# Moving the last pair's division and the split of the first mix weights across a stage boundary

## The chip, the cores and the metric

The kernel runs on one core of a Trainium2 chip. The metric is device time in microseconds (us) of one execution: the median of the runs, which lie from 1552.79 to 1553.43 us.

## The reference, cut to what matters

A graph layer and a linear attention over the same rows are added to x, and a mixture of experts to the result. All is in float32, T = 1250 rows of C = 768.

```python
# xn = layernorm(x);  x1 = x + gnn(xn) + mix(xn);  out = x1 + ffn(layernorm(x1))
# mix: 12 heads of 64; q', k' are random features (256 per head)
d_inv = 1.0 / einsum('bhnm,bhm->bhn', q_prime, k_prime.sum(-2))
context = einsum('bhnm,bhnd->bhmd', k_prime, v)
out = einsum('bhnm,bhmd,bhn->bhnd', q_prime, context, d_inv)   # the division
return out.transpose(...).reshape(B, N, C) @ w_proj.T          # the mix product
```

## The kernel before, in words

The program is a sequence of stages. Each is a block in which every engine (PE, ACT, DVE, POOL, SP) runs a list of its own, written out by hand, and which ends with a barrier of all engines. Data pass between engines by counting semaphores. Float32 products are made of three: each operand is split into a high part (ACT copies it into a rounded type) and a low part (DVE subtracts), and `three_products` adds high x high, high x low and low x high in PSUM (lines 102 to 104).

Two stages matter here, `queries` and `mix`.

**`queries`.** Heads are taken in pairs, so there are HP = 6 pairs, and rows in NT = 10 blocks of TP = 125, 60 slots in all (SLOTS). Every engine runs `slot(s)` for each s; a step that belongs to slot g runs at s = g + its lag. In each slot PE makes features, DVE their maximum, ACT the exponentials, PE transposes them, and every two slots PE multiplies them by the pair's context; ACT copies that output (`o_f`, L1489) and SP stores it to `att_raw` in DRAM (L1391). Each head's output has the divisor as one more row. When a pair's five chunks are stored, its division begins, once per pair: SP loads the divisors of both heads (L1401), DVE inverts them (L1554), SP stores them to `inverse` (L1408) and waits for that store; then it loads the numerators into `upper` (L1414) and the inverses, broadcast to 64 partitions a head, into `lower` (L1416). POOL multiplies (L1440), ACT takes the high part (L1496), DVE the low part (L1559), into `att_hi` and `att_lo`, which hold a plane of 1250 columns per pair. The lags of these steps are 15, 16, 22 and 26, so the last pair's run after the slots themselves have ended. Near the end of the slots SP also issues the load of the first mix weights into `staging` (L1385, slot 55).

**`mix`.** It multiplies the attention rows by the projection weights, 768 x 768, taken as two column halves h of 384. SP loads the second half into `raw_u` (L1649), the gate's weights (L1650) and, as buffers come free, the first expert's weights (L1651 to L1655). ACT and DVE split the two halves (L1725, L1758). PE then goes through the row blocks: for each i both halves, n = 2i + h, with 6 pairs k of three products each, into PSUM bank n % 4; from n = 4 on it waits until DVE has added the bank to x1 (L1770). DVE then makes the row block's norm (L1773 to L1785; ACT takes a root between, L1735). Two row blocks later PE transposes the normed rows (`logits`, L1676) and multiplies those of the block before by the gate (L1692); ACT copies the transposed rows out of PSUM (L1743). The buffer `room` holds the queries' operands, `att_hi` and the split weights at different times.

## Time and profile before

| | |
|---|---|
| median of 3 runs | 1553.4 us |
| the profiled execution | 1554.46 us |
| its span | 1552.7 us |
| mean granted clock of PE | 0.939 |
| PE busy | 1341.0 us (86%) |
| DVE busy | 818.1 us (53%) |
| ACT busy | 624.9 us (40%) |
| POOL busy | 544.0 us (35%) |

The span runs from the first to the last recorded instruction; the execution's time has 1.8 us more around it. Busy time of PE is modelled from pipelined products, so that successive rows may overlap; their starts are the better measure. A timeline row gives the start, the duration, the engine, the line and operation, the tile written and those read, and in brackets how long the engine had been idle before and what released it. Rows of "SPq" are issues of transfers, not the transfers themselves.

### The profile page before, as it was taken

Reading aid. Unit: us, or ns where it says so; the run is one execution under the profiler, and the core shown is the slowest. Engines: PE = TensorE matmul, PEld = TensorE weight load, DVE = VectorE, ACT = ScalarE, POOL = GpSimd, SP = SyncE. Lnnn points to the kernel's source line nnn. Section 1 sums busy time; section 2 is a strip of 40 time slices with the busy share of each in tenths; the row PEclk is TensorE's granted clock in tenths of the full one; section 3 lists DMA queues with packets and bytes.
Section 4 is the critical chain, followed back from the end, with each engine's and each line's share of the span. In section 5 each row is a group of like instructions: output and inputs, shape, how many; then the busy total and the mean of one; then the engine's idle time right before and its main releaser. Section 6 shows DMA issues by size and latency. Waiting matters only on the chain. (4 is left out here: it accounts for less than half of the span.)

```text
span 1552.7 us, 24863 instructions
## 1 busy us (share of the span) xinstructions
PE 1341.0 (86%) x8828; PEld 1267.8 (82%) x8828; DVE 818.1 (53%) x1508; ACT 624.9 (40%) x1222; POOL 544.0 (35%) x378
## 2 busy tenths in 40 slices
PE   6999979993488859979984598999998999999993
PEld 6899967883466649978874597999998999999993
DVE  7870018872599973227874455233234555555641
ACT  3222137760588840117774123212023444444430
POOL 0037768785000006011211000107002666666753
PEclk9999988996699979989997799999999999999997
DMA  5533333223200030002534511102235777878763
GB/s 206 231 129 96 110 82 68 55 65 122 116 1 0 1 122 1 0 34 54 132 89 110 179 51 62 63 1 70 87 109 193 235 234 232 246 239 243 237 161 59
DMA packets 58937, 175.63 MB, mean 113 GB/s; under 512 B 27751, under 2 KB 34461, under 8 KB 49643
## 3 DMA queue, kind: packets, MB, share of 16 engines
q1 hardware_dynamic: 44299, 135.86, 26.0%
q0 software_dynamic: 14560, 38.69, 10.8%
q8 instruction: 54, 0.88, 0.2%
q14 instruction: 24, 0.20, 0.0%
HBM read 128.75 MB, written 45.57 MB: 112 GB/s over the span
## 5 line engine op out<-in xcount | busy, mean ns | idle before, releaser
L102 PE MATMUL bank<-room 128*128 128x256 f32 (+2 forms) x1092 | 316.4, 290 | 33.4 <-DVE mix_lo L1758 28.0
L103 PE MATMUL bank<-att_lo,room 128*128 128x256 f32 (+1 forms) x972 | 274.4, 282 | 0.0
L102 PEld LDWEIGHTS bank<-room 128*128 128x128 f32 (+1 forms) x1092 | 207.8, 190 | 34.6 <-DVE mix_lo L1758 28.7
L116 POOL DMA_INDIRECT edges<-set_pair,set_row x160 | 208.8, 1305 | 55.6 <-issue 46.5
L103 PEld LDWEIGHTS bank<-att_lo,room 128*128 128x128 f32 x972 | 185.2, 191 | 0.0
L2001 POOL TENSOR_TENSOR lo_d<-raw_d,room 128x2304 fp32r<-128x2304 f32 x19 | 109.5, 5764 | 160.9 <-ACT room L2152 160.9
L104 PE MATMUL bank<-room,lo_g 128*128 128x256 f32 (+1 forms) x486 | 137.8, 283 | 0.0
L104 PE MATMUL bank<-room,lo_u 128*128 128x256 f32 (+1 forms) x486 | 136.6, 281 | 0.0
L102 PE MATMUL bank<-room,unit_h_hi 128*128 128x384 f32 (+1 forms) x324 | 115.6, 357 | 13.2 <-POOL lo_d L2001 8.1
L104 PE MATMUL bank<-room,unit_h_lo 128*128 128x384 f32 (+1 forms) x324 | 110.8, 342 | 0.0
L103 PE MATMUL bank<-lo_d,unit_h_hi 128*128 128x384 f32 (+1 forms) x324 | 110.8, 342 | 0.0
L2208 DVE TENSOR_TENSOR lo_g<-staging,room 128x2304 fp32r<-128x2304 f32 x19 | 57.0, 3000 | 100.8 <-ACT room L2152 100.8
L2018 POOL DMA_INDIRECT out<-x,targets x34 | 82.3, 2421 | 39.1 <-DVE x L2251 19.0
L104 PEld LDWEIGHTS bank<-room,lo_g 128*128 128x128 f32 x486 | 92.6, 191 | 0.0
L104 PEld LDWEIGHTS bank<-room,lo_u 128*128 128x128 f32 x486 | 91.4, 188 | 0.0
L806 PE MATMUL bank<-x 128*125 128x418 bf16 x288 | 66.6, 365 | 24.5 <-DVE x L708 24.5
L2172 ACT ACTIVATE unit_h_hi<-h_f 128x768 fp32r<-128x768 f32 (+1 forms) x27 | 22.7, 842 | 158.9 <-PE bank L104 152.4
L806 PEld LDWEIGHTS bank<-x 128*125 128x125 bf16 x288 | 40.1, 139 | 49.4 <-DVE adj L722 17.6
L102 PEld LDWEIGHTS bank<-room,unit_h_hi 128*128 128x128 f32 (+1 forms) x324 | 62.2, 192 | 18.0 <-DVE x L2251 9.0
L102 PE MATMUL bank<-gnn_hi,room 128*125 128x384 f32 x120 | 44.3, 369 | 37.0 <-DVE gnn_lo L697 37.0
L102 PE MATMUL bank<-room,w_hi 128*128 128x418 f32 (+1 forms) x216 | 76.1, 352 | 0.0
L104 PE MATMUL bank<-room,w_lo 128*128 128x418 f32 (+1 forms) x216 | 75.9, 351 | 0.0
(317 smaller groups left out, 3586.4 us busy)
## 6 DMA issues: line engine op xcount, KB each, us to landing
raw_d<-in_experts SPq DMA_DIRECT2D x19, 1152.0 KB, 5.2
staging<-in_experts SPq DMA_DIRECT2D x19, 1152.0 KB, 6.6
raw_u<-in_experts SPq DMA_DIRECT2D x19, 1152.0 KB, 6.5
xn<-room SPq DMA_DIRECT2D x2, 3750.0 KB, 14.9
qk<-stage SPq DMA_DIRECT2D x4, 1875.0 KB
room<-xn POOLq DMA_DIRECT2D x2, 3750.0 KB, 16.4
staging<-in_w_pieces SPq DMA_DIRECT2D x6, 1152.0 KB, 7.8
att_raw<-o_f SPq DMA_DIRECT2D x30, 128.9 KB
```

The lines of the kernel that those rows point to most:

```text
L102: pe.matmul(out, a_hi, b_hi, start=(k == 0), stop=False)
L103: pe.matmul(out, a_hi, b_lo, start=False, stop=False)
L104: return pe.matmul(out, a_lo, b_hi, start=False, stop=(k == n - 1))
L116: pool.indirect_dma_start(m["edges"], bass.IndirectOffsetOnAxis(ap=row[:, u:u + 1], axis=0), pair[:, u, :], None).then_inc(m["scattered"][ ...
L806: pe.matmul(banks[v][0:TP, 0:CH], hot_src[q][:], hot_dst[q][:], start=(u == 0), stop=(u == U - 1)).then_inc(hot_used, 1)
L2001: pool.tensor_tensor(w_lo["d"][:], raw["d"][:], f32(w_hi["d"][:]), ALU.subtract).then_inc(lo_r["d"], 1)
L2018: pool.indirect_dma_start(m["out"], bass.IndirectOffsetOnAxis(ap=targets[at][:, u:u + 1], axis=0), y_f[UB * at + u][:], None, compute_op=A ...
L2172: act.activation(h_hi[:, 0:3 * nt], h_f[:, 0:3 * nt], ACT.Copy).then_inc(h_hi_r, 1)
L2208: dve.tensor_tensor(w_lo[w][:], raw[w][:], f32(w_hi[w][:]), ALU.subtract).then_inc(lo_r[w], 1)
```

## The change

It does four things.

1. The last pair's division leaves `queries`: `drive` ends ten slots earlier, and `divides` replaces `live` for its steps, so that only five pairs are divided there.
2. In its place, at the end of `queries`, ACT and DVE split the first half of the mix weights, in two pieces of 1152 columns. The low part lies in `room` now.
3. In `mix`, SP first loads the last pair's divisors and numerators, then the second weights, stores the inverses when DVE has made them, loads them broadcast, and then goes on to the gate's and the experts' weights. DVE multiplies (no longer POOL) in pieces of 500 and 750 columns, and ACT and DVE split these. The buffers are those of `raw_d` and `ctx`.
4. PE makes the first weights' half for the first four row blocks without the last pair (60 products), waits for its first 500 columns, adds it (12 products), then makes the second half of these four blocks, and goes on block by block. DVE adds in the same order.

```diff
             m["att_lo"] = keep("att_lo", [P, HP, T], F32R, mid)
+            m["divisors"] = keep("divisors", [TP, 2, NT], F32, mid)
             queries(nc, m)
...
+        w_hi_r, w_lo_r = sem("m_w_hi"), sem("m_w_lo")
+        m["last_pair"] = o_stored, d_in, inverted, d_out, parts_in, divided, a_hi_r, a_lo_r
+        m["mix_weights"] = w_hi_r, w_lo_r
+        w_hi, w_lo = [m["room"][:, i * KB * HC:(i + 1) * KB * HC] for i in (0, 2)]
+        WHOLE = [slice(0, KB // 2 * HC), slice(KB // 2 * HC, KB * HC)]
         block = ctx.enter_context(nc.Block())
 
         def drive(slot):
-            for s in range(SLOTS + N_LAG - NT + 1):
+            for s in range(SLOTS + N_LAG - 2 * NT + 1):
                 slot(s)
 
         def live(s, lag=0):
 
             return 0 <= s - lag < SLOTS
+
+        def divides(s, lag):
+
+            return 0 <= s - lag < SLOTS - NT and (s - lag) % NT == 0
...
-                if live(s, D_LAG) and (s - D_LAG) % NT == 0:
+                if divides(s, D_LAG):
...
+            act.wait_ge(product, SLOTS)
+            act.wait_ge(m["staged"], 32)
+            for half in WHOLE:
+                act.activation(w_hi[:, half], m["staging"][:, half], ACT.Copy).then_inc(w_hi_r, 1)
...
+            for h, half in enumerate(WHOLE):
+                dve.wait_ge(w_hi_r, h + 1)
+                dve.tensor_tensor(w_lo[:, half], m["staging"][:, half], f32(w_hi[:, half]), ALU.subtract
+                                  ).then_inc(w_lo_r, 1)
...
-        w_lo = [keep(f"mix_lo{i}", [P, KB, HC], F32R, ctx) for i in range(2)]
+        w_lo = [m["room"][:, 2 * KB * HC:3 * KB * HC].rearrange("p (k c) -> p k c", k=KB),
+                keep("mix_lo1", [P, KB, HC], F32R, ctx)]
+        upper, lower = m["raw_d"][:, 0:T], m["ctx"][:].rearrange("p h b d -> p (h b d)")[:, 0:T]
+        divisors = m["divisors"]
+        FIRST = 4
+        ORDER = [(i, h) for h in range(2) for i in range(FIRST)] + [(i, h) for i in range(FIRST, NT) for h in range(2)]
+        PIECES = [slice(0, FIRST * TP), slice(FIRST * TP, T)]
...
+            chunks = HP * NT // 2
+            for v, done in enumerate(o_stored):
+                sp.wait_ge(done, 16 * len(range(v, chunks, len(o_stored))))
+            for j in range(2):
+                h = 2 * (HP - 1) + j
+                sp.dma_start(divisors[:, j, :], m["att_raw"][h, D, :].rearrange("(p c) -> p c", p=TP)).then_inc(d_in, 16)
+            for j in range(2):
+                h = 2 * (HP - 1) + j
+                sp.dma_start(upper[j * D:(j + 1) * D, :], m["att_raw"][h, 0:D, :]).then_inc(parts_in, 16)
             sp.dma_start(raw[1], a["w_pieces"][9].rearrange("p (k c) -> p k c", k=KB)).then_inc(w_loaded, 16)
+            sp.wait_ge(inverted, HP)
+            for j in range(2):
+                h = 2 * (HP - 1) + j
+                sp.dma_start(m["inverse"][h, :].rearrange("(p c) -> p c", p=TP), divisors[:, j, :]).then_inc(d_out, 16)
+            sp.wait_ge(d_out, 32 * HP)
+            for j in range(2):
+                h = 2 * (HP - 1) + j
+                sp.dma_start(lower[j * D:(j + 1) * D, :], m["inverse"][h:h + 1, :].broadcast_to([D, T])
+                             ).then_inc(parts_in, 16)
             sp.dma_start(gate[:].rearrange("p k e -> p (k e)"), a["gate_t"]).then_inc(gate_loaded, 16)
+            sp.dma_start(m["staging"][:], a["experts"][0, NE]).then_inc(m["staged"], 16)
+            sp.wait_ge(lo_r, 3)
+            sp.dma_start(m["raw_u"][:], a["experts"][1, NE]).then_inc(m["u_loaded"], 16)
+            sp.wait_ge(a_lo_r, 1 + HP - 1 + 2)
             sp.dma_start(m["raw_d"][:], a["experts"][2, NE]).then_inc(m["d_loaded"], 16)
-            sp.wait_ge(lo_r, 1)
-            sp.dma_start(m["staging"][:], a["experts"][0, NE]).then_inc(m["staged"], 16)
-            sp.wait_ge(lo_r, 2)
-            sp.dma_start(m["raw_u"][:], a["experts"][1, NE]).then_inc(m["u_loaded"], 16)
             for i in range(NT):
...
-            for i in range(NT + L_LAG):
-                if i < NT:
-                    for h in range(2):
-                        n = 2 * i + h
-                        if i == 0:
-                            pe.wait_ge(lo_r, h + 1)
-                        if n >= 4:
-                            pe.wait_ge(added, n - 3)
-                        for k in range(HP):
-                            done = three_products(
-                                pe, banks[n % 4][0:TP, 0:HC], m["att_hi"][:, k, i * TP:(i + 1) * TP],
-                                m["att_lo"][:, k, i * TP:(i + 1) * TP], w_hi[h][:, k, :], w_lo[h][:, k, :], k, HP)
-                        done.then_inc(product, 1)
-                if i >= L_LAG:
+            def products(n, ks):
+                i, h = ORDER[n]
+                for k in ks:
+                    done = three_products(
+                        pe, banks[n % 4][0:TP, 0:HC], m["att_hi"][:, k, i * TP:(i + 1) * TP],
+                        m["att_lo"][:, k, i * TP:(i + 1) * TP], w_hi[h][:, k, :], w_lo[h][:, k, :], k, HP)
+                if ks[-1] == HP - 1:
+                    done.then_inc(product, 1)
+
+            pe.wait_ge(lo_r, 2)
+            for n in range(FIRST):
+                products(n, range(HP - 1))
+            pe.wait_ge(a_lo_r, 1 + HP - 1 + 1)
+            for n in range(FIRST):
+                products(n, [HP - 1])
+            for n in range(FIRST, 2 * NT):
+                i, h = ORDER[n]
+                if n == FIRST:
+                    pe.wait_ge(lo_r, 3)
+                if n == 2 * FIRST:
+                    pe.wait_ge(a_lo_r, 1 + HP - 1 + 2)
+                pe.wait_ge(added, n - 3)
+                products(n, range(HP))
+                if h and i >= L_LAG:
                     logits(i - L_LAG)
+            for i in range(NT - L_LAG, NT):
+                logits(i)
...
-            for n in range(2):
-                act.wait_ge(w_loaded if n else m["staged"], 16 if n else 32)
-                act.activation(w_hi[n][:], raw[n], ACT.Copy).then_inc(hi_r, 1)
+            act.wait_ge(w_loaded, 16)
+            act.activation(w_hi[1], raw[1], ACT.Copy).then_inc(hi_r, 1)
+            for c, cols in enumerate(PIECES):
+                act.wait_ge(divided, HP - 1 + c + 1)
+                act.activation(m["att_hi"][:, HP - 1, cols], upper[:, cols], ACT.Copy).then_inc(a_hi_r, 1)
...
-            for n in range(2):
-                dve.wait_ge(hi_r, n + 1)
-                dve.tensor_tensor(w_lo[n][:], raw[n], f32(w_hi[n][:]), ALU.subtract).then_inc(lo_r, 1)
+            dve.wait_ge(d_in, 32 * HP)
+            dve.reciprocal(divisors[:], divisors[:]).then_inc(inverted, 1)
+            dve.wait_ge(hi_r, 3)
+            dve.tensor_tensor(w_lo[1][:], raw[1], f32(w_hi[1]), ALU.subtract).then_inc(lo_r, 1)
+            dve.wait_ge(parts_in, 64 * HP)
+            for cols in PIECES:
+                dve.tensor_tensor(upper[:, cols], upper[:, cols], lower[:, cols], ALU.mult).then_inc(divided, 1)
+            for c, cols in enumerate(PIECES):
+                dve.wait_ge(a_hi_r, HP - 1 + c + 1)
+                dve.tensor_tensor(m["att_lo"][:, HP - 1, cols], upper[:, cols], f32(m["att_hi"][:, HP - 1, cols]),
+                                  ALU.subtract).then_inc(a_lo_r, 1)
...
-            for i in range(NT):
-                for h in range(2):
-                    dve.wait_ge(product, 2 * i + h + 1)
-                    at = x1[:, i, h * HC:(h + 1) * HC]
-                    dve.tensor_tensor(at, at, banks[(2 * i + h) % 4][0:TP, 0:HC], ALU.add).then_inc(added, 1)
-                dve.wait_ge(added, 2 * i + 2)
+            for n, (i, side) in enumerate(ORDER):
+                dve.wait_ge(product, n + 1)
+                at = x1[:, i, side * HC:(side + 1) * HC]
+                dve.tensor_tensor(at, at, banks[n % 4][0:TP, 0:HC], ALU.add).then_inc(added, 1)
+                if side == 0:
+                    continue
+                dve.wait_ge(added, n + 1)
```

On SP the last pair's transfers stand behind the branch into the mix stage (L1647 before, L1675 now), with the second weights between them. First the end of SP's list in `queries` and the start of it in `mix`, before:

```order
L1391 DMA att_raw<-o_f 66x2x250 [waits o_copied] x5
L1401 DMA divisors<-att_raw 125x10 [waits o_stored0,o_stored1,o_stored2]
L1401 DMA divisors<-att_raw 125x10
L1408 DMA inverse<-divisors 125x10 [waits inverted]
L1408 DMA inverse<-divisors 125x10
L1414 DMA upper<-att_raw 64x1250 [waits divisors_out,att_lo_r]
L1416 DMA lower<-inverse 64x1250
L1414 DMA upper<-att_raw 64x1250
L1416 DMA lower<-inverse 64x1250
L1337 UNCONDITIONAL_BRANCH
L1647 UNCONDITIONAL_BRANCH [waits barrier_Pool_Activation_PE_DVE_SP_release]
L1649 DMA raw_u<-in_w_pieces 128x2304
```

Now (`raw_d` is the numerators' buffer, `ctx` that of the broadcast inverses):

```order
L1401 DMA att_raw<-o_f 66x2x250 [waits o_copied] x5
L1338 UNCONDITIONAL_BRANCH
L1675 UNCONDITIONAL_BRANCH [waits barrier_Pool_Activation_PE_DVE_SP_release]
L1682 DMA divisors<-att_raw 125x10 [waits o_stored2,o_stored1,o_stored0]
L1682 DMA divisors<-att_raw 125x10
L1685 DMA raw_d<-att_raw 64x1250 x2
L1686 DMA raw_u<-in_w_pieces 128x2304
L1690 DMA inverse<-divisors 125x10 [waits inverted]
L1690 DMA inverse<-divisors 125x10
L1694 DMA ctx<-inverse 64x1250 [waits divisors_out]
L1694 DMA ctx<-inverse 64x1250
L1696 DMA gate<-in_gate_t 128x48
```

The numerators and the second weights are issued ahead of the inverses; the broadcast loads stand alone behind the wait for them.

On DVE, the same place before (the fifth pair's low part, the last pair's two steps, the branch, the weights):

```order
L1559 TENSOR_TENSOR att_lo<-upper,room 128x1250
L1554 RECIPROCAL divisors<-divisors 125x20
L1559 TENSOR_TENSOR att_lo<-upper,room 128x1250
L1337 UNCONDITIONAL_BRANCH
L1753 UNCONDITIONAL_BRANCH
L1758 TENSOR_TENSOR mix_lo<-staging,room 128x2304
L1758 TENSOR_TENSOR mix_lo<-raw_u,room 128x2304
L1770 TENSOR_TENSOR x<-x,bank 125x384 x2
```

Now:

```order
L1574 TENSOR_TENSOR att_lo<-upper,room 128x1250
L1584 TENSOR_TENSOR room<-staging,room 128x1152 x2
L1338 UNCONDITIONAL_BRANCH
L1814 UNCONDITIONAL_BRANCH
L1818 RECIPROCAL divisors<-divisors 125x20
L1820 TENSOR_TENSOR mix_lo<-raw_u,room 128x2304
L1823 TENSOR_TENSOR raw_d<-raw_d,ctx 128x500
L1823 TENSOR_TENSOR raw_d<-raw_d,ctx 128x750
L1826 TENSOR_TENSOR att_lo<-raw_d,room 128x500
L1826 TENSOR_TENSOR att_lo<-raw_d,room 128x750
L1838 TENSOR_TENSOR x<-x,bank 125x384 x5
```

The first weights' low part stands ahead of the branch, the second weights' low part ahead of the multiplication, and five additions come before the first norm, where it was two.

## Rows read from the trace of the kernel before

**Rows 1.** Timeline of PE, 836 to 892 us: start us, us, engine line op tiles [idle before <-releaser]

```profile
838.92 0.45 PE L102 MATMUL bank<-f_hi,c_hi 128*66 128x250 f32 x1 [3.40 <-ACT o_f L1489]
...
869.42 0.68 PE L102 MATMUL bank<-room 128*125 128x384 f32 x1 [27.76 <-DVE mix_lo L1758]
...
872.47 0.41 PE L102 MATMUL bank<-room 128*125 128x384 f32 x1
...
878.32 0.34 PE L102 MATMUL bank<-room 128*125 128x384 f32 x1
...
888.17 0.34 PE L104 MATMUL bank<-room,att_lo 128*125 128x384 f32 x1
```

**Rows 2.** Timeline of ACT, 836 to 870 us

```profile
838.19 0.58 ACT L1489 ACTIVATE o_f<-bank 66x500 f32<-66x500 f32 x1 [3.90 <-DMA att_raw<-o_f]
...
842.18 1.23 ACT L1496 ACTIVATE room<-upper 128x1250 fp32r<-128x1250 f32 x1
...
864.65 2.12 ACT L1725 ACTIVATE room<-staging 128x2304 fp32r<-128x2304 f32 x1 [1.80 <-PEq L1337]
...
869.75 2.12 ACT L1725 ACTIVATE room<-raw_u 128x2304 fp32r<-128x2304 f32 x1 [2.98 <-DMA raw_u<-in_w_pieces]
```

**Rows 3.** Timeline of DVE, 836 to 870 us

```profile
843.44 1.46 DVE L1559 TENSOR_TENSOR att_lo<-upper,room 128x1250 fp32r<-128x1250 f32 x1 [8.44 <-ACT room L1496]
...
846.49 0.28 DVE L1554 RECIPROCAL divisors<-divisors 125x20 f32<-125x20 f32 x1 [1.58 <-DMA divisors<-att_raw]
...
862.89 1.46 DVE L1559 TENSOR_TENSOR att_lo<-upper,room 128x1250 fp32r<-128x1250 f32 x1 [16.12 <-ACT room L1496]
...
866.81 2.56 DVE L1758 TENSOR_TENSOR mix_lo<-staging,room 128x2304 fp32r<-128x2304 f32 x1 [2.46 <-ACT room L1725]
```

**Rows 4.** Timeline of POOL, 840 to 900 us

```profile
858.76 2.82 POOL L1440 TENSOR_TENSOR upper<-upper,lower 128x1250 f32<-128x1250 f32 x1 [18.14 <-DMA lower<-inverse]
```

**Rows 5.** Timeline of SP's queue, 820 to 900 us (issues)

```profile
826.85 0.64 SPq L1408 DMA_DIRECT2D inverse<-divisors  x2
...
828.77 0.45 SPq L1414 DMA_DIRECT2D upper<-att_raw  x1
...
831.26 11.39 SPq L1391 DMA_DIRECT2D att_raw<-o_f  x5
...
844.50 0.65 SPq L1401 DMA_DIRECT2D divisors<-att_raw  x2
...
846.87 0.87 SPq L1408 DMA_DIRECT2D inverse<-divisors  x2
...
850.37 0.46 SPq L1414 DMA_DIRECT2D upper<-att_raw  x1
...
864.62 0.36 SPq L1649 DMA_DIRECT2D raw_u<-in_w_pieces  x1
```

**Rows 6.** DMA rate from 844 to 864 us, 40 slices of 0.5 us

```profile
GB/s 2 0 5 12 3 0 0 10 8 0 18 1 0 0 0 140 140 390 210 220 210 210 260 220 210 210 130 10 0 0 0 0 0 0 0 0 0 0 0 0
```

**Rows 7.** Windows: PE, PEld, DVE, ACT, POOL busy, granted clock, DMA share, GB/s

```profile
841.30:869.40 28.10, 0.36 (x2) 0.00 (x0) 5.76 (x4) 5.08 (x4) 2.82 (x1) 0.50 0.37 98
966.00:972.00 6.00, 5.88 (x29) 5.88 (x30) 2.54 (x2) 0.00 (x0) 0.00 (x0) 0.53 0.80 304
```

**Rows 8.** Timeline of PE, 897 to 903 us: logits, next product

```profile
897.38 0.80 PE L1676 MATMUL bank<-ident,xn_rows 125*128 125x125 f32 x6
...
899.50 0.44 PE L102 MATMUL bank<-room 128*125 128x384 f32 x1
```

**Rows 9.** Timeline of DVE, 877 to 882 us: two row blocks

```profile
877.99 0.55 DVE L1770 TENSOR_TENSOR x<-x,bank 125x384 f32<-125x384 f32 x1 [3.06 <-PE bank L104]
...
881.86 0.54 DVE L1770 TENSOR_TENSOR x<-x,bank 125x384 f32<-125x384 f32 x1
```

**Rows 10.** Timeline of ACT, 880 to 894 us: root, copies

```profile
880.06 0.20 ACT L1735 ACTIVATE rstd<-spread 125x1 f32<-125x1 f32 x1 [6.89 <-DVE spread L1777]
...
892.82 0.84 ACT L1743 ACTIVATE xn_t<-bank 128x375 f32<-128x375 f32 x2
```

More of the change, by code:

```diff
@@ L1352, in queries @@
         lower = keep("lower", [P, T], F32, ctx)
-        divisors = keep("divisors", [TP, 2, NT], F32, ctx)
+        divisors = m["divisors"]
         F_BANKS, T_BANKS = banks[0:FR], banks[FR:FR + TR]
@@ L1402, in slot @@
                             "j (p c) -> (j p) c", p=TP)).then_inc(d_in, 16)
-                if live(s, D_LAG + 1) and (s - D_LAG - 1) % NT == 0:
+                if divides(s, D_LAG + 1):
                     n = (s - D_LAG - 1) // NT
@@ L1436, in slot @@
                     load(n + 2, n % 2)
-                if live(s, M_LAG) and (s - M_LAG) % NT == 0:
+                if divides(s, M_LAG):
                     n = (s - M_LAG) // NT
@@ L1492, in slot @@
                     high(s // NT + 1, s % NT - 5)
-                if live(s, N_LAG) and (s - N_LAG) % NT == 0:
+                if divides(s, N_LAG):
                     n = (s - N_LAG) // NT
@@ L1550, in slot @@
                         read_diag(s // NT + 1)
-                if live(s, D_LAG + 2) and (s - D_LAG - 2) % NT == 0:
+                if divides(s, D_LAG + 2):
                     n = (s - D_LAG - 2) // NT
@@ L1554, in slot @@
                     dve.reciprocal(divisors[:], divisors[:]).then_inc(inverted, 1)
-                if live(s, N_LAG) and (s - N_LAG) % NT == 0:
+                if divides(s, N_LAG):
                     n = (s - N_LAG) // NT
@@ L1626, in mix @@
         w_hi = [m["room"][:, i * KB * HC:(i + 1) * KB * HC].rearrange("p (k c) -> p k c", k=KB) for i in range(2)]
-        w_lo = [keep(f"mix_lo{i}", [P, KB, HC], F32R, ctx) for i in range(2)]
+        w_lo = [m["room"][:, 2 * KB * HC:3 * KB * HC].rearrange("p (k c) -> p k c", k=KB),
+                keep("mix_lo1", [P, KB, HC], F32R, ctx)]
+        upper, lower = m["raw_d"][:, 0:T], m["ctx"][:].rearrange("p h b d -> p (h b d)")[:, 0:T]
+        divisors = m["divisors"]
+        FIRST = 4
+        ORDER = [(i, h) for h in range(2) for i in range(FIRST)] + [(i, h) for i in range(FIRST, NT) for h in range(2)]
+        PIECES = [slice(0, FIRST * TP), slice(FIRST * TP, T)]
         stats = keep("stats2", [TP, NT, 2, 6], F32, ctx)
@@ L1636, in mix @@
         l_t = [keep(f"l_t{i}", [NE, TP], F32, ctx) for i in range(2)]
-        w_loaded, hi_r, lo_r, product = sem("m_w_loaded"), sem("m_w_hi"), sem("m_w_lo"), sem("m_product")
+        w_loaded, product = sem("m_w_loaded"), sem("m_product")
+        hi_r, lo_r = m["mix_weights"]
+        o_stored, d_in, inverted, d_out, parts_in, divided, a_hi_r, a_lo_r = m["last_pair"]
         added, var_r, sd_r = sem("m_added"), sem("m_var"), sem("m_sd")
```

## Prediction

> **What bounds the kernel now.** I read the timeline of PE first, because PE is busy 86% of the span and any pause of its own is lost time. At 838.92 it issues the last output products of the queries' stage, and it takes up again only at 869.42, after 27.76 us of pause that a DVE instruction ends [rows 1]. What fills the pause is read from the other engines, in order of time. ACT takes the fifth pair's high half at 842.18 [rows 2], DVE its low half at 843.44, done at 844.90 [rows 3]. Then comes the last pair's division, a chain of small steps: divisors back at 844.50, reciprocal at 846.49, inverse out at 846.87, the four wide loads from 850.37 [rows 3, 5], product on POOL from 858.76 to 861.58 [rows 4], split done on DVE at 862.89 + 1.46 = 864.35 [rows 3]. SP's first issue in the mix stage stands at 864.62 [rows 5], so a change of stage costs 0.27 us. Then ACT (2.12 us from 864.65) and DVE (2.56 us from 866.81) split the first mix weights [rows 2, 3], and PE starts. The pause is thus two chains end to end, 19.5 us of division and 5 us of weights, and the first mix products need only the second one, if they leave the last pair out.
>
> **The queries' tail.** Up to 844.90 nothing moves. ACT's two new halves are each half of a 2.12 us copy: from 843.41 (842.18 + 1.23) to 845.5 [rows 2]. DVE takes its halves behind the fifth pair's split: from 844.90, half of 2.56 us each plus some 0.05 of start, to 847.5 [rows 3]. Removed from the tail is the division. With 0.27 us for the change of stage the mix starts at 847.8 instead of 864.6. It waits on no load: the staging load was issued far earlier, and ACT did not wait on it in the trace before (its 1.80 us ahead of 864.65 is the barrier [rows 2]). PE then needs only the two weight halves and starts at 847.9, **21.5 us earlier** than 869.42.
>
> **The first 60 products.** Four row blocks, five pairs, three products. The engine is cold: the pause has a granted clock of 0.50, 1.2 GHz [rows 7], and nine products from 869.42 to 872.47 took 0.34 us each, against (888.17 - 878.32) / 56 = 0.176 us warm [rows 1]. So 9 x 0.34 + 51 x 0.176 = 12.0 us, and they end at 859.9.
>
> **The last pair, now under them.** SP issues at 847.8 two divisor loads (0.65 us), two loads of the raw halves (0.45 to 0.6 each) and the second weights (0.36) [rows 5], and is free at 850.0. The divisors took 2.0 us from 844.50 to 846.49 [rows 3, 5]: reciprocal at 849.9, inverse issued at 850.3. Here is the term I had to choose. Before, this small store had an empty queue and took 1.9 us to the next issue (826.85 to 828.77), once 3.5 (846.87 to 850.37) [rows 5]. Now 1.28/2 = 0.64 MB of raw halves and 1.18 MB of weights are queued ahead of it. The nearest row is the store of o_f issued at 831.26, right behind such a block of 1.28 MB [rows 5]: ACT was held 3.90 us for it, until 838.19 [rows 2], 6.9 us after its issue. So I take SP's queue as first in, first out. The wide halves moved from 851.5 to 857.5, twelve slices that sum to 1.28 MB, that is 3.0 us for two of the four, 1.1 us behind the first issue [rows 5, 6]. The weights took 5.1 us from 864.62 to 869.75 [rows 2, 5], of which about 3 is data. Raw halves from 849.6 to 852.6, weights to 855.5, inverse landed 0.8 later (1.9 less the 1.1 of start): 856.3. Then the two broadcast loads: 1.1 start, 3.0 data, and 1.2 from the last data (857.5) to the instruction that waited (858.76) [rows 4, 6]: 861.6.
> The Trainium skill, page "DMA: Bandwidth & Descriptors", section "Issuing engines are not separate DMA queues", says that DMAs from different engines interleave on the same 16 engines. If that held inside SP's own queue too, the inverse would land near 852.3 and the broadcast loads near 858.5, and the sum would gain only 0.8 us more, for the reason that follows.
> On DVE the reciprocal is followed by the second weights' low half. It needs the weights (856.1) and ACT's 2.12 us (858.2), and is done 2.56 us later, at 860.8. Only behind it stands the multiplication, so 860.8 is the floor, whatever the parts do. With the parts at 861.6: 500 columns at 1.46/1250 us each [rows 3] are 0.6, 750 are 0.9, then the low half of the first piece 0.6, while ACT's copy lies beside the second multiplication. With 0.1 for handing over, PE may go on at **863.8**. It has then stood 3.9 us.
>
> **From there on.** After a pause of 3.40 us PE had come back with 0.45 us for a 250-column product at 838.92 [rows 1] and the low clock of that stretch [rows 7]; I take it as cold again. The last pair's 12 products: 9 x 0.34 + 3 x 0.176 = 3.6, to 867.4. Three second halves, 54 x 0.176 = 9.5, to 876.9; the first transposes 0.8 [rows 8], to 877.7; the fourth, 3.2, to 880.9. Now DVE is late: four second halves in a row each bring a whole norm. A row block costs it 3.87 us (877.99 to 881.86) [rows 9], against 3.2 us of products. Starting at 870.7, two blocks end at 878.4, the third's variance is there 2.07 us later (877.99 to ACT's root at 880.06 [rows 9, 10]), at 880.5, and ACT, which takes root and copies in that order, hands the transposed rows over 1.0 us after that (the pair of copies takes 0.84 [rows 10]): 881.5. PE waits 0.6 us, and its transposes and logits take 2.1 us (897.38 to 899.50) [rows 8]: the ninth half's products start at 883.6, where they started at 899.50. Behind that point both kernels do the same on every engine: two halves and one set of logits per row block on PE, 8.4 us by these figures, against DVE's 3.87 and one more addition and one low half.
>
> Costed at nothing: POOL's multiplication (2.82 us), gone; the gate load moved behind the broadcasts, first read near 881 and landed near 863; the three expert loads, issued by 865 and first read at the stage's end. Without that cover, a load like the weights' costs its 5.1 us [rows 5].
>
> **Sum.** 21.5 earlier, less the 3.9 of the new pause, less 1.5 for the second cold start (9 x 0.164), less 0.6 for the transposes, plus 0.4 that the stretch from 869.42 to 899.50 held beyond its work (30.1 against 9 x 0.34 + 135 x 0.176 + 0.8 + 2.1 = 29.7): 899.50 - 883.6 = **15.9 us**. The profiled execution took 1554.46 with a span of 1552.7 and would take 1538.6, span 1536.8. Against the median of the runs, 1553.4, which lies 1.1 below it, this is **1537.5 us**. Differences below 0.2% (3 us) can't be told from none here.
>
> **Rivals.**
> 1. *The pause is short and the clock holds (0.2).* If the parts come by 860.8 (an inverse that is not held up by the weights), PE goes on at 863.0; if the first products also end late, since a cold stretch can last longer (the window 966 to 972 has a clock of 0.53 [rows 7]), the pause is near 2 us and the 1.5 us of cold start falls away. Gain 15.9 + 0.8 + 1.5 = 18.2: 1535.2. For it: DVE's floor is near the forecast anyway. Against it: the store that took 6.9 us.
> 2. *The pair comes later (0.2).* The inverse may take the 3.5 us that it took once, the broadcast loads may share the engines with the expert load queued behind them, the mix stage may lag at its start. Each is 1 to 2 us, all together 4: 1541.5. PE's pause takes the whole of it.
> 3. *Nothing is gained (0.03).* The split weights might not lie in the tail or the products might wait for the pair all the same. The order of instructions speaks against it: DVE's halves stand ahead of the stage's branch.
> 4. *Slower: PE stays at the low clock (0.02).* Place: from 863.8. The 300 products left (less 9 already counted) at 0.34 instead of 0.176 would cost 291 x 0.164 = 47.7 us: 1585. It decides from about 97 more cold products, some 33 us, on. Against it: PE got its clock back within 3.05 us at 869.42 [rows 1] and within 6 at 966 [rows 7]. The Trainium skill, page "TensorE: Matmul & The Clock Gate", section "Seeing it yourself", reports a clock stuck low for more than 50 us; by that figure, as an estimate, some 150 products would run cold and the time be 1562. No row of this trace shows such a stretch under steady work.
>
> **Numbers.** The forecast has 0.55, and its neighbours 1 and 2 hold most of the rest. The range, 1533.5 to 1542.0, goes a little beyond rival 1 (floor of DVE, no transposes' wait and a fast second start: 1.7 more) and takes in rival 2. Over 3 us faster: 0.95; within: 0.03; slower: 0.02.
>
> **What would show it.** PE's first mix product near 848; sixty products, then a pause of about 4 us ended by DVE's low half of the first 500 columns near 863.8; a cold restart; the inverse store's landing behind the second weights, with the broadcasts issued near 856; a wait of some 0.6 us at the second transposes; the same rows per row block afterwards. I am wrong if the broadcasts are issued by 853 (no queueing), if the queries' tail ends much after 847.8, or if the ninth half starts outside 880 to 888.

## The result, and the profile after

| | before | changed |
|---|---|---|
| median of 4 runs | 1553.1 us | 1536.31 us |
| lowest, highest | 1552.40, 1553.43 | 1535.41, 1538.17 |
| span of the profiled execution | 1552.7 us | 1534.6 us |
| granted clock, mean of the execution | 0.939 | 0.941 |

The ratio is 0.9894, with a 95% interval from 0.9877 to 0.9911: faster by 16.8 us, where 15.9 us and 1537.5 us were forecast.

To compare kernels, this part of the document measures a **stretch**: from ACT's high half of the fifth pair (842.18 before [rows 2]), the last step that no variant moves, to the first product of the ninth half (899.50 before [rows 8]). Before, it is 57.32 us. "Into the stretch" counts from its start. In the changed kernel the stretch starts at 838.62. First PE's timeline in the changed kernel, which answers to [rows 1, 8]:

```profile
835.36 0.45 PE L102 MATMUL bank<-f_hi,c_hi 128*66 128x250 f32 x1 [2.66 <-ACT o_f L1499]
...
844.21 0.65 PE L102 MATMUL bank<-room 128*125 128x384 f32 x1 [6.11 <-PEq L1338]
...
848.50 0.52 PE L103 MATMUL bank<-room 128*125 128x384 f32 x1
...
861.57 0.68 PE L102 MATMUL bank<-room 128*125 128x384 f32 x1 [4.41 <-DVE att_lo L1826]
...
880.02 0.83 PE L1722 MATMUL bank<-ident,xn_rows 125*128 125x125 f32 x6 [0.82 <-ACT xn_t L1804]
880.78 1.46 PE L1738 MATMUL bank<-xn_t,gate 128*8 128x125 f32 x12
882.17 0.44 PE L102 MATMUL bank<-room 128*125 128x384 f32 x1
```

The stretch ends at 882.17, so it is 43.55 us long, 13.8 us less than before. PE's mix starts 5.59 us into it, where it was 27.24. The sixty products run until 857.16 (861.57 less the pause of 4.41). The row at 848.50 is the 14th and last slow one of the first run of products. After the pause comes a second cold start, and the second transposes wait 0.82 us for ACT. Before there was one pause of 27.76 us, which began 0.5 us ahead of the stretch.

SP's queue in the changed kernel, against [rows 5]:

```profile
844.24 0.65 SPq L1682 DMA_DIRECT2D divisors<-att_raw  x2
844.93 1.09 SPq L1685 DMA_DIRECT2D raw_d<-att_raw  x2
846.39 0.36 SPq L1686 DMA_DIRECT2D raw_u<-in_w_pieces  x1
846.81 0.69 SPq L1690 DMA_DIRECT2D inverse<-divisors  x2
854.14 1.09 SPq L1694 DMA_DIRECT2D ctx<-inverse  x2
```

From the first inverse store to the broadcast loads, 7.33 us pass. Before it was 3.50 in this place (3.07 to 3.50 in the four profiles of that kernel, with nothing large queued) and 1.92 a pair earlier. ACT in the changed kernel, against [rows 2]:

```profile
838.62 1.23 ACT L1506 ACTIVATE room<-upper 128x1250 fp32r<-128x1250 f32 x1
839.76 2.20 ACT L1516 ACTIVATE room<-staging 128x1152 fp32r<-128x1152 f32 x2
853.59 2.13 ACT L1782 ACTIVATE room<-raw_u 128x2304 fp32r<-128x2304 f32 x1 [11.62 <-DMA raw_u<-in_w_pieces]
```

DVE in the changed kernel, against [rows 3] and, for the multiplication, [rows 4]:

```profile
841.27 2.62 DVE L1584 TENSOR_TENSOR room<-staging,room 128x1152 fp32r<-128x1152 f32 x2
846.26 0.28 DVE L1818 RECIPROCAL divisors<-divisors 125x20 f32<-125x20 f32 x1 [2.37 <-DMA divisors<-att_raw]
855.75 2.56 DVE L1820 TENSOR_TENSOR mix_lo<-raw_u,room 128x2304 fp32r<-128x2304 f32 x1 [9.21 <-ACT room L1782]
859.39 1.53 DVE L1823 TENSOR_TENSOR raw_d<-raw_d,ctx 128x500 f32<-128x500 f32 x2 [1.09 <-DMA ctx<-inverse]
860.84 0.67 DVE L1826 TENSOR_TENSOR att_lo<-raw_d,room 128x500 fp32r<-128x500 f32 x1
```

ACT's and DVE's rows together show the order of the chain: the second weights are there for ACT at 853.59, DVE is done with them at 855.75 + 2.56 = 858.31, and only 1.09 us later do the broadcast inverses let the multiplication begin. The transfers from 844 to 864 us, in slices of 0.5 us, changed kernel, against [rows 6]:

```profile
GB/s 0 0 9 11 150 130 340 220 230 279 188 147 221 479 350 461 313 159 9 0 0 0 70 220 310 220 260 200 303 281 276 498 350 516 350 461 406 369 479 369
```

Data move without a break from 846.0 to 853.0: these are the raw halves and the weights, 1.82 MB. Then come three slices in which no data move: the inverse's landing, the next issue (854.14) and the start of its data. The windows about the pause, with columns as in [rows 7]:

```profile
854.00:857.00 3.00, 3.00 (x18) 2.83 (x16) 1.25 (x1) 1.71 (x1) 0.00 (x0) 1.00 0.51 137
...
857.00:860.00 3.00, 0.16 (x1) 0.00 (x0) 1.91 (x3) 0.00 (x0) 0.00 (x0) 0.86 1.05 303
...
860.00:863.60 3.60, 2.03 (x6) 2.03 (x7) 3.01 (x5) 2.73 (x3) 0.00 (x0) 0.50 0.99 415
...
863.60:867.00 3.40, 3.40 (x15) 3.40 (x15) 1.66 (x3) 0.00 (x0) 0.00 (x0) 0.65 0.97 361
```

The granted clock is 1.00 before the pause, falls in it, is 0.50 in the window in which PE takes up again, and 0.65 in the next.

### The profile page after: what moved, and what is told of

The parts are those of the page before. It is cut to its first block and busy times, and to the rows that moved or that the text cites. A ratio compares the mean times of both kernels' runs of the same rounds, so it can differ in the third digit from the quotient of the medians.

```text
span 1534.6 us, 24867 instructions
## 1 busy us (share of the span) xinstructions
PE 1343.8 (88%) x8828; PEld 1271.3 (83%) x8828; DVE 831.1 (54%) x1512; ACT 624.6 (41%) x1224; POOL 540.3 (35%) x377
## 5 line engine op out<-in xcount | busy, mean ns | idle before, releaser
L102 PE MATMUL bank<-room 128*128 128x256 f32 (+2 forms) x1092 | 317.4, 291 | 15.9 <-PEq L1338 6.1
L116 POOL DMA_INDIRECT edges<-set_pair,set_row x160 | 204.8, 1280 | 55.6 <-issue 46.5
L2278 DVE TENSOR_TENSOR lo_g<-staging,room 128x2304 fp32r<-128x2304 f32 x19 | 69.3, 3646 | 99.9 <-ACT room L2222 99.9
L2088 POOL DMA_INDIRECT out<-x,targets x34 | 78.2, 2301 | 42.9 <-DVE x L2321 16.6
L709 DVE TENSOR_SCALAR x<-x 128x418 bf16<-128x418 int16 x288 | 76.0, 326 | 0.0
## 6 DMA issues: line engine op xcount, KB each, us to landing
room<-xn POOLq DMA_DIRECT2D x2, 3750.0 KB, 16.2
```

The lines of the kernel that those rows point to most:

```text
L102: pe.matmul(out, a_hi, b_hi, start=(k == 0), stop=False)
L116: pool.indirect_dma_start(m["edges"], bass.IndirectOffsetOnAxis(ap=row[:, u:u + 1], axis=0), pair[:, u, :], None).then_inc(m["scattered"][ ...
L709: dve.tensor_scalar(hot_dst[q][:], iota[:], table[:, bass.ds(col, 1), 1], None, ALU.is_equal).then_inc(hot_ready, 1)
L2088: pool.indirect_dma_start(m["out"], bass.IndirectOffsetOnAxis(ap=targets[at][:, u:u + 1], axis=0), y_f[UB * at + u][:], None, compute_op=A ...
L2278: dve.tensor_tensor(w_lo[w][:], raw[w][:], f32(w_hi[w][:]), ALU.subtract).then_inc(lo_r[w], 1)
```

## Experiments

Six variants were run, and both kernels again. All the profiles show scatter of 1 to 3 us in the stages ahead of the changed code, so each variant is read by its stretch, and its time stands beside it.

### Both kernels again

The kernel before, unchanged, with 10 runs:

> The kernel before, unchanged, once more with a profile. The stretch from ACT's high half of the fifth pair to the ninth half's first product was 57.32 us, the graph stage's first weights (ACT gnn_hi) began at 398.41, and 443.77 us lay between that and the fifth pair's high half. In the five profiles with the change or a variant of it, gnn_hi began at 395.44 to 397.54 and the second distance was 443.09 to 445.10. Theory (the 3 us by which the changed kernel was ahead before the changed code begins are scatter of the stages ahead, not an effect of the change): the stretch is again 57.3 within 0.3, the two marks move by 1 us or more. Rival (the moved buffer or the longer program speeds the stages ahead): gnn_hi again at 398.4 within 0.3.

Median 1551.59 us, ratio to the kernel before 0.9992 (0.9983 to 1.0002). Stretch 56.95; gnn_hi began at 398.69, 443.24 us ahead of the stretch. The stretch repeats within 0.4 us, a little more than the 0.3 that were expected. The mark did not move by the 1 us that the theory asked for, so the rival stood.

The changed kernel, unchanged, with 4 runs beside the same 23 runs of before (median 1552.55, 1549.41 to 1555.74):

> The changed kernel, unchanged, once more, on the chip of the other three. Theory: stretch 43.5 within 0.3 again; time 13.8 us below before in the mean, with 1 to 2 us of scatter from the stages ahead, so 1537 to 1540 against 1553. Rival: 16.8 us below before again (1536.3), so that some 3 us of the gain lie outside the stretch.

Median 1538.15 us, ratio 0.9908 (0.9893 to 0.9923), 14.4 us faster. The time is in the expected range; the stretch, 44.62, is outside the 0.3 us. The broadcast loads were issued 15.80 us into the stretch and not 15.52, and PE went on at 23.33 instead of 22.95. That is 0.4 us of the 1.07. The other 0.7 are clock: behind the pause 17 products were slow where it had been 13. The first run of products had 9 slow ones instead of 14 and ended 0.7 us earlier, but that only made the pause longer (5.47 us). The row that ends the pause, in PE's timeline of this run:

```profile
864.08 0.68 PE L102 MATMUL bank<-room 128*125 128x384 f32 x1 [5.47 <-DVE att_lo L1826]
```

gnn_hi began at 396.32.

To settle the marks ahead, three more profiles were taken of unchanged kernels:

> The kernel before, a third profile. Both profiles of it began the graph stage's first weights (ACT gnn_hi) at 398.41 and 398.69, all seven of kernels with the change or a part of it at 395.44 to 397.54. Theory (scatter of the stages ahead): this one falls below 398 or one of the changed ones above it. Rival (a steady 1 to 2 us of the stages ahead comes with the change): 398.4 to 398.7 again.

> As the third profile of the kernel before: gnn_hi below 398 if it is scatter, 398.4 to 398.7 if it is steady; the stretch 57.1 within 0.4 either way.

> The changed kernel, a third profile. Stretches so far 43.55 and 44.62, with a pause of 4.41 and 5.47 us. Theory: stretch between 43 and 45, with the whole difference in when the broadcast loads land. gnn_hi anywhere from 395 to 399 if that is scatter, 395.4 to 396.5 if it is steady.

The third profile of before has gnn_hi at 397.54 and a stretch of 57.86, the fourth 399.15 and 56.94. ACT's timeline, third profile of before:

```profile
397.54 2.12 ACT L745 ACTIVATE gnn_hi<-staging 128x2304 fp32r<-128x2304 f32 x1 [31.67 <-PEq L942]
```

The third profile of the changed kernel has it at 396.88, and a stretch of 43.47, with the pause read from PE's timeline:

```profile
845.12 0.66 PE L102 MATMUL bank<-room 128*125 128x384 f32 x1 [6.11 <-PEq L1338]
...
862.22 0.68 PE L102 MATMUL bank<-room 128*125 128x384 f32 x1 [4.11 <-DVE att_lo L1826]
```

In this third profile PE went on at 22.68, and 14 products behind the pause were slow. So it does not hold that the whole difference lies in when the broadcast loads land: from PE's second start to the end of the stretch the three profiles have 20.60, 21.29 and 20.79 us.

The mean stretch is thus 57.27 us before (57.32, 56.95, 57.86, 56.94) and 43.88 after (43.55, 44.62, 43.47): **13.4 us** are the change's own. The mean of the four and three spans is 1551.5 and 1535.3, 16.2 apart. The start of gnn_hi accounts for 2.2 us of the rest (398.45 against 396.21 in the mean), although no instruction ahead of it was altered; 0.5 lies between it and the stretch and 0.1 behind. Neither theory came out whole. The mark scatters by 1.6 us within one kernel, and one profile of before lies as low as the highest of the variants (397.54 in both), so there is scatter; but the kernels with the change lie lower on the whole (396.21 against 398.45), and why is open. The place of the divisors' buffer, which the change moves, hardly explains it: the variant with the tail split alone, below, leaves that buffer where it was and has gnn_hi at 396.64.

### The second part undone: the weights split in the mix stage

The two loops behind `drive(slot)` in `queries` are taken out, and these lines added in `mix`, for ACT, DVE and SP in this order:

```diff
+            act.wait_ge(m["staged"], 32)
+            for half in WHOLE:
+                act.activation(flat_hi[:, half], m["staging"][:, half], ACT.Copy).then_inc(hi_r, 1)
             act.wait_ge(w_loaded, 16)
...
             dve.reciprocal(divisors[:], divisors[:]).then_inc(inverted, 1)
+            for h, half in enumerate(WHOLE):
+                dve.wait_ge(hi_r, h + 1)
+                dve.tensor_tensor(flat_lo[:, half], m["staging"][:, half], f32(flat_hi[:, half]), ALU.subtract
+                                  ).then_inc(lo_r, 1)
...
+            sp.wait_ge(lo_r, 2)
             sp.dma_start(m["staging"][:], a["experts"][0, NE]).then_inc(m["staged"], 16)
```

> The change with its second part undone: the first weights are split at the start of the mix stage again (two halves of 1152 on ACT and DVE, DVE's behind the reciprocal), nothing else moved. Measure: from ACT's high half of the fifth pair to the ninth half's first product, 43.55 us in the changed kernel (838.62 to 882.17), 57.32 before (842.18 to 899.50). Theory (the pause belongs to the chain of transfers, which starts at the barrier): the barrier comes 2.5 us earlier, the chain with it, so the pair's first 500 columns are ready 2.5 us earlier; PE starts its sixty products 2.4 us later and has next to no pause (under 1 us against 4.41), keeps the fast clock, and the stretch is 4 to 4.5 us shorter: 39.2, about 1532 us. Rival (what counts is how early PE starts, the split in the tail is what was gained): 2.4 us longer, 46, about 1539 us.

Measured: 1535.32 us, ratio 0.9891 (0.9877 to 0.9905). The stretch began at 842.14 and was 39.91 us long, 3.6 to 4.7 less than the changed kernel's three. PE's timeline of this variant:

```profile
849.99 0.69 PE L102 MATMUL bank<-room 128*125 128x384 f32 x1 [8.37 <-DVE room L1821]
...
863.43 0.44 PE L102 MATMUL bank<-room 128*125 128x384 f32 x1 [0.74 <-DVE att_lo L1830]
...
882.05 0.45 PE L102 MATMUL bank<-room 128*125 128x384 f32 x1
```

PE starts 7.85 us into the stretch, 2.26 later than in the changed kernel, and pauses for 0.74 us where that paused for 4.41, with 12 slow products in all instead of 27. So the change's second part, the split in the tail, costs about 4 us next to the rest of the change alone. Against the first profile it is 3.6: PE goes on 21.29 us into the stretch and not 22.95, which is 1.7, and no product behind the short pause is slow, which is about the rest. The chain of transfers did start 2.5 us earlier, as expected (SP's first issue at 3.08 and not 5.62), and the broadcast loads were issued 2.4 us earlier (13.09), but the multiplication began only 1.7 us earlier (19.12), 6.0 us after that issue and not 5.3. Hence 39.91 and not 39.2. In the total the difference is less clear to see (the changed kernel had 1536.31 and 1538.15), since the stages ahead scatter by as much.

### The weights' load behind the inverse stores

```diff
-            sp.dma_start(raw[1], a["w_pieces"][9].rearrange("p (k c) -> p k c", k=KB)).then_inc(w_loaded, 16)
             sp.wait_ge(inverted, HP)
             for j in range(2):
                 h = 2 * (HP - 1) + j
                 sp.dma_start(m["inverse"][h, :].rearrange("(p c) -> p c", p=TP), divisors[:, j, :]).then_inc(d_out, 16)
+            sp.dma_start(raw[1], a["w_pieces"][9].rearrange("p (k c) -> p k c", k=KB)).then_inc(w_loaded, 16)
             sp.wait_ge(d_out, 32 * HP)
```

> The changed kernel with one issue moved on SP: the second weights' load stands behind the two inverse stores instead of ahead of them. Theory (SP's queue is first in, first out): the inverse no longer waits for the weights, so the broadcast loads are issued some 2.5 us after the inverse instead of 7.3 (846.81 to 854.14), but their data now queue behind the weights; they land about 1 us or more ahead of the time that DVE is ready for them, and DVE's low half of the second weights becomes the last: stretch 1.1 us shorter than 43.55, about 1535 us. Rival (the inverse was slow by itself, its landing in DRAM under load): the 7.3 us stay at 6 or more and nothing is gained.

Measured: 1538.43 us, ratio 0.9905 (0.9891 to 0.9919), stretch 43.38. SP's queue of this variant:

```profile
849.26 0.64 SPq L1689 DMA_DIRECT2D inverse<-divisors  x2
849.95 0.36 SPq L1690 DMA_DIRECT2D raw_u<-in_w_pieces  x1
853.53 1.10 SPq L1694 DMA_DIRECT2D ctx<-inverse  x2
```

From the inverse stores to the broadcasts 4.27 us pass now instead of 7.33. The same interval is 4.09 and 4.91 us in the two other variants that have the weights behind the inverse stores (the next one and the balanced one), and 6.68 to 7.61 in the five profiles that have them ahead (7.33, 7.61, 7.05, 7.44, 6.68). So what is queued ahead holds the small store up: the queue serves in order. How much of the remaining 4.27 the raw halves cost is less clear, since in this place the store took 3.07 to 3.50 us in the kernel before with nothing large queued; against that they cost about 1 us. The expected gain of 1.1 us did not come, though; the weights reached ACT 15.91 us into the stretch instead of 14.97. ACT's timeline of this variant:

```profile
857.39 2.13 ACT L1782 ACTIVATE room<-raw_u 128x2304 fp32r<-128x2304 f32 x1 [12.57 <-DMA raw_u<-in_w_pieces]
```

DVE's low half of them then ended at 20.6, and the pair's pieces followed at once. The wait had moved from the broadcasts to the weights, at the same price.

### The pair ahead of the second weights on every engine

SP issues the weights' load behind the two broadcast loads, DVE takes its low half of w[1] behind the pair's pieces, and ACT:

```diff
-            act.wait_ge(w_loaded, 16)
-            act.activation(w_hi[1], raw[1], ACT.Copy).then_inc(hi_r, 1)
             for c, cols in enumerate(PIECES):
                 act.wait_ge(divided, HP - 1 + c + 1)
                 act.activation(m["att_hi"][:, HP - 1, cols], upper[:, cols], ACT.Copy).then_inc(a_hi_r, 1)
+            act.wait_ge(w_loaded, 16)
+            act.activation(w_hi[1], raw[1], ACT.Copy).then_inc(hi_r, 1)
```

> The changed kernel with the pair put ahead of the second weights everywhere: SP issues the second weights' load behind the broadcast loads, ACT and DVE split the pair ahead of the second weights. Theory: broadcasts issued near 849.5, landed near 854, first 500 columns ready near 856, so PE goes from the 60 products (end 857.2) straight into the 12 of the last pair, to 859.3; then it waits for the second weights: load issued near 851, landed near 857.6, ACT 2.1, DVE 2.6: 862.4, against 866.1 for the same product now. Stretch 2.5 to 3.7 us shorter, 40 to 41, depending on whether a pause of 3 us costs the clock; about 1533 us. Rival (pause only moved, no gain): 43.5, since weights and pair share one queue and the sum of their bytes decides.

Measured: 1539.26 us (1534.75 to 1541.81), ratio 0.9912 (0.9897 to 0.9926), stretch 44.07. PE's timeline of this variant:

```profile
860.46 0.44 PE L102 MATMUL bank<-room 128*125 128x384 f32 x1 [1.13 <-DVE att_lo L1824]
...
867.53 0.66 PE L102 MATMUL bank<-room 128*125 128x384 f32 x1 [4.71 <-DVE x L1838]
```

The rival was right. The first pause shrank to 1.13 us, and a second one of 4.71 opened behind the 12 products: the weights landed only 20.8 us into the stretch, and DVE split them ahead of its additions, which give the PSUM banks back. The same two windows show what a pause costs in clock:

```profile
860.00:863.00 3.00, 2.35 (x12) 2.03 (x12) 1.35 (x2) 1.47 (x2) 0.00 (x0) 1.00 1.01 408
...
867.50:871.00 3.50, 3.47 (x11) 3.50 (x12) 1.28 (x3) 0.00 (x0) 0.00 (x0) 0.53 0.81 300
```

After 1.13 us the clock is still 1.00, after 4.71 it is 0.53.

### Work in the pause

```diff
+            for r in range(22):
+                pe.matmul(banks[5][0:TP, 0:HC], m["att_hi"][:, r % 5, 0:TP], w_hi[0][:, r % 5, :],
+                          start=True, stop=True)
             pe.wait_ge(a_lo_r, 1 + HP - 1 + 1)
```

> The changed kernel with 22 more products into an unused PSUM bank (thrown away) between the sixty and the wait for the pair: about 3.9 us of work at the fast clock inside the pause of 4.41 us. It measures what the cold restart costs by itself. Theory: the pause ends at the same time, but the clock holds at 1.0 and the 13 products that took 0.32 us each take 0.176: stretch 1.9 us shorter, 41.7, about 1534.5 us. Rival (the slow products after the pause have to do with the operands or the weights' loads, not with the clock): no change.

Measured: 1535.24 us, ratio 0.9886 (0.9872 to 0.9901), stretch 41.26, with 15 slow products instead of 27 and no pause left. Windows of this variant, from the last of the sixty on:

```profile
858.00:863.00 5.00, 5.00 (x29) 4.70 (x27) 4.00 (x4) 1.10 (x2) 0.00 (x0) 1.00 0.98 313
...
863.00:868.00 5.00, 4.89 (x29) 4.87 (x29) 2.88 (x6) 1.64 (x2) 0.00 (x0) 1.00 0.97 382
```

The clock stays at 1.00 throughout. Of the 2.3 us by which the stretch is under the first profile's 43.55, some 0.3 come from a pair that was ready that much earlier; 2.0 are the cold restart.

### The tail split alone

The kernel before with the change's second part only; the division, the order of the products and SP's list stay as they were.

```diff
+                if s == SLOTS + N_LAG - NT:
+                    act.wait_ge(product, SLOTS)
+                    act.wait_ge(m["staged"], 32)
+                    for half in WHOLE:
+                        act.activation(w_hi[:, half], m["staging"][:, half], ACT.Copy).then_inc(w_hi_r, 1)
                 if live(s, N_LAG) and (s - N_LAG) % NT == 0:
...
+                if s == SLOTS + N_LAG - NT:
+                    for h, half in enumerate(WHOLE):
+                        dve.wait_ge(w_hi_r, h + 1)
+                        dve.tensor_tensor(w_lo[:, half], m["staging"][:, half], f32(w_hi[:, half]), ALU.subtract
+                                          ).then_inc(w_lo_r, 1)
```

> The kernel before with the change's second part alone: the first weights are split in the queries' tail, while ACT and DVE wait for the last pair's transfers; the division stays where it was, the products keep their order. Theory (a start is worth nothing when the next operand is late): PE starts 4.7 us earlier, 22.5 us into the stretch, makes the first half's 18 products and then waits about 5 us for the second weights, which land when they did; the clock may drop once more. Stretch 57.3 to 59, no gain, about 1553 us. Rival (the 4.7 us are saved): 52.6, 1548.4 us.

Measured: 1553.52 us in 10 runs, ratio 1.001 (0.9999 to 1.0021), stretch 59.27. PE's timeline of this variant:

```profile
862.77 0.65 PE L102 MATMUL bank<-room 128*125 128x384 f32 x1 [22.85 <-PEq L1337]
...
872.71 0.68 PE L102 MATMUL bank<-room 128*125 128x384 f32 x1 [4.66 <-DVE mix_lo L1772]
```

Theory and measurement agree. PE starts 22.33 us into the stretch, 4.91 earlier than in the first profile of before, makes 18 products, and then waits 4.66 us for the second weights and starts cold a second time (25 slow products). The start was gained and handed back, and the stretch is 2.0 us longer than in the first profile of before and than the mean of its four, about the price of a second cold start.

### The balanced variant

The variant with the split in the mix stage, and two moves more: SP issues the second weights behind the inverse stores, and on DVE:

```diff
-            dve.wait_ge(d_in, 32 * HP)
-            dve.reciprocal(divisors[:], divisors[:]).then_inc(inverted, 1)
             for h, half in enumerate(WHOLE):
                 dve.wait_ge(hi_r, h + 1)
                 dve.tensor_tensor(flat_lo[:, half], m["staging"][:, half], f32(flat_hi[:, half]), ALU.subtract
                                   ).then_inc(lo_r, 1)
+                if h == 0:
+                    dve.wait_ge(d_in, 32 * HP)
+                    dve.reciprocal(divisors[:], divisors[:]).then_inc(inverted, 1)
```

> The variant that splits the first weights in the mix stage (stretch 39.91), with two moves more: DVE takes the reciprocal between the two low halves instead of ahead of them, and SP issues the second weights behind the inverse stores. Theory: PE starts 0.75 us earlier (7.1 into the stretch), the sixty end near 20.0; the broadcasts land ahead of the weights' low half, which ends near 18.1, so the pair's first 500 columns are ready near 20.3, 1.0 us earlier than before: stretch 38.9, about 1 us under the variant, 4.6 under the change. Rival (the weights' load loses what the inverse wins, as when that issue alone was moved): 39.9 or more.

Measured: 1534.56 us in 6 runs (1529.25 to 1538.88), ratio 0.9884 (0.9865 to 0.9903), stretch 38.87, where 38.9 was expected. PE's timeline of this variant, which shows no pause between its start and the second transposes:

```profile
847.67 0.68 PE L102 MATMUL bank<-room 128*125 128x384 f32 x1 [7.56 <-DVE room L1819]
...
879.50 0.45 PE L102 MATMUL bank<-room 128*125 128x384 f32 x1
```

DVE's timeline of this variant:

```profile
844.86 1.36 DVE L1819 TENSOR_TENSOR room<-staging,room 128x1152 fp32r<-128x1152 f32 x1 [1.50 <-ACT room L1778]
846.13 0.27 DVE L1823 RECIPROCAL divisors<-divisors 125x20 f32<-125x20 f32 x1
...
856.25 2.56 DVE L1825 TENSOR_TENSOR mix_lo<-raw_u,room 128x2304 fp32r<-128x2304 f32 x1 [8.63 <-ACT room L1780]
858.72 1.52 DVE L1828 TENSOR_TENSOR raw_d<-raw_d,ctx 128x500 f32<-128x500 f32 x2
860.16 0.67 DVE L1831 TENSOR_TENSOR att_lo<-raw_d,room 128x500 fp32r<-128x500 f32 x1
```

The weights' low half ends at 858.81, and the multiplication follows without a wait for the broadcasts; its first piece's low half is done at 860.83, 20.2 us into the stretch, and the sixty products cover it. Its stretch is 5.0 us under the changed kernel's mean, and its median is under every other here; the intervals of the ratios overlap, so on total time alone it is not told apart from the changed kernel.

## Why the prediction was right, step by step

Times into the stretch (from 842.18 in the forecast, from 838.62 in the profile):

| step | forecast | measured |
|---|---|---|
| PE starts | 5.7 | 5.59 |
| inverse stores issued | 8.1 | 8.19 |
| second weights at ACT | 13.9 | 14.97 |
| broadcasts issued | 14.1 | 15.52 |
| sixty products end | 17.7 | 18.54 |
| DVE done with the weights | 18.6 | 19.69 |
| multiplication starts | 19.4 | 20.77 |
| PE goes on | 21.6 | 22.95 |
| ninth half starts | 41.4 | 43.55 |

**The tail and the start** held to 0.1 us: DVE's halves took 2.62 together, and the barrier cost 0.35 where 0.27 was taken.

**SP's queue, first in, first out,** was the choice on which the sum rested, and it was right: 6.7 to 7.6 us with the weights ahead of the inverse, 4.1 to 4.9 without. The Trainium skill, page "DMA: Bandwidth & Descriptors", section "Queues, rings and completion order", says that each DMA engine consumes the descriptors of one ring in their order. The runs agree. The interleaving that the forecast set against it, which the Trainium skill, same page, section "Issuing engines are not separate DMA queues", states for DMAs of different engines, would have had the broadcasts issued near 10 us into the stretch instead of 15.52, so it does not hold within SP's one queue.

**The term mis-sized** is the weights' data. I took about 3 us for 1.18 MB behind the raw halves. The rate row shows that the raw halves' 0.64 MB were through by about 849.0, in 3.0 us as taken, and the weights then needed until 853.0, 4.0 us: the first three slices ran at 188, 147 and 221 GB/s before the rate rose to 479, 350, 461 and 313. With 0.3 more from the last data to the next issue this is the 1.4 us by which the broadcasts, and with them PE's second start, came late. No row of the forecast had shown the 3 us. The trace of the kernel before has the same load, issued at 864.62 with nothing ahead of it; the transfers there from 860 to 880 us, in slices of 0.5 us:

```profile
GB/s 0 0 0 0 0 0 0 0 0 0 0 184 129 295 424 461 350 498 380 387 479 369 516 332 406 369 461 387 461 240 18 111 147 369 461 387 442 387 37 0
```

The seven slices from 865.5 on sum to 1.17 MB, so the load took about 3.5 us there, and its first three were slow too. Half of the miss could have been read before.

**The cold start** was counted as 9 products each time, from one row of before. It was 14 and 13: 0.8 us more in the sixty, which the pause absorbed, and 0.6 us more behind it, which nothing covers. In the second profile it was 9 and 17: the sum is nearly the same, but the stretch is 0.7 us longer for it. The pause of 4.41 us against 3.9 is the 1.4 late less those 0.8. What the clock costs at the second start was right in kind and low in size: 1.5 forecast, 2.0 by the experiment with work in the pause.

**DVE's four norms in a row** held up the second transposes by 0.82 us (0.6 forecast), and 0.81 to 0.83 in every variant with the new order. The three sizes (1.4 us of the transfers, 0.6 of the clock, 0.2 here) together make the stretch 2.1 us longer than forecast, 43.55 against 41.4.

**The gain** in the total was larger than the stretch shows, 16.8 against 13.8 us, and so the median came within 1.2 us of the forecast partly by luck: the stages ahead were some 3 us faster in the changed kernel's profile than in that of before. In the later runs of both the difference was 14.4 us. The forecast of 15.9 lies between the two, and 2.5 us above the 13.4 that the stretch gives in the mean.

**The rivals.** The first needed parts by DVE's floor and a short pause; neither came, though the balanced variant, three moves away from the changed kernel, has the parts by then and no pause at all. The second (the pair later) is what happened in part: 1.4 us of its 4. The third and fourth fell: PE did not wait for the pair with its sixty, and the clock came back within 14 products (17 in the second profile). What the forecast missed is that its own pause was a sign of a bad balance. It counted the tail split as gained at PE's start. Its own sum had DVE's halves hold the barrier from 844.90 to 847.5, but it did not ask what that costs the longer chain, which stands behind the barrier.

## What to carry to other kernels

When two chains meet at a barrier, work put ahead of the barrier to let one of them start early delays the other; put it there only if the delayed one has slack. After filling a pause, look for the operand that is late next: here the pair, then the second weights, then the banks. Reordering the loads within the one queue only moved the wait (stretches 43.38 and 44.07). A small transfer on which a chain hangs belongs ahead of the large ones in its queue, but it wins nothing if the large ones become the last to land.

## What the runs showed of the hardware that was not expected

- The number of slow products at a start from idle varied in the same place of the same program: 9, 12, 18 and 8 in the four profiles of the kernel before, 13, 17 and 14 behind the pause of the changed one. One row of one profile is a poor price for it, and two stretches that differ by less than 1 us are not told apart by one profile each.
- The clock survived a pause of 1.13 us (granted clock 1.00 after it), and was down after pauses of 2.66 (the first PE row above: 0.45 us for a 250-column product at 835.36, where those ahead of the pause took 0.28), 4.41, 4.66 and 4.71 us.
- The load of the second weights did not start at the rate that it reached later: behind the raw halves 147 to 221 GB/s for 1.5 us, then 313 to 479; with nothing ahead of it, in the kernel before, 129 to 295 for 1.5 us, then 350 to 498.
- The stages ahead of the changed code moved by 2.2 us in the mean between kernels whose instructions are the same there. The cause is open. The variant with the tail split alone has the mark at 396.64 and leaves the divisors' buffer where it was; where the program lies was not varied by itself, and one kernel alone scatters by 1.6 us.
